# Two-layer graph network on eight cores: the first eight adjacency tiles lose their padded rows and join the one tensor

### Which function is being tuned?

```
# x (8192, 128) float32, adj (8192, 8192) int32 of 0 and 1
def gnn0(h, adj, W, b):
    a = (adj == 1).astype(h.dtype)
    return (einsum('ij,jf->if', a, h) / a.sum(axis=1, keepdims=True)) @ W.T + b

def gnn1(h, adj, W, a):
    wh = h @ W
    e = wh @ a[:128] + (wh @ a[128:]).T
    e = where(e > 0, e, 0.2 * e)
    e = where(adj > 0, e, -9e15)
    return elu(softmax(e, axis=-1) @ wh)

h = maximum(layernorm(x), 0);  x = x + gnn0(h, adj, W0, b0)
h = maximum(layernorm(x), 0);  x = x + gnn1(h, adj, W1, a1)
return x
```

### What was edited?

All 256 tiles become one input tensor without pads. The x parts keep theirs. The loads go to the same slots in the same order and are the same in number and size.

```diff
-PADDED = 8
-def two_layer_gnn(nc, x, first_adj, adj, rows, out):
+def two_layer_gnn(nc, x, adj, rows, out):
...
-    STEPS = PADDED + adj.shape[0]
+    STEPS = adj.shape[0]
...
-                    tile = first_adj[g] if g < PADDED else adj[g - PADDED]
-                    sp.dma_start(adj_in[:, g % ADJ_RING, lo:hi], tile[:, lo:hi]).then_inc(loaded, 16)
+                    sp.dma_start(adj_in[:, g % ADJ_RING, lo:hi], adj[g][:, lo:hi]).then_inc(loaded, 16)
...
-        in_maps.append({"in_x": np.concatenate(parts), "in_first_adj": np.pad(steps[:PADDED], ((0, 0), (0, 0), (0, PAD))),
-                        "in_adj": np.ascontiguousarray(steps[PADDED:]), **shared})
+        in_maps.append({"in_x": np.concatenate(parts), "in_adj": steps, **shared})
...
-    arrays = {k: in_maps[0][k] for k in ("in_x", "in_first_adj", "in_adj", "in_rows")}
+    arrays = {k: in_maps[0][k] for k in ("in_x", "in_adj", "in_rows")}
```

### What does the profiler show before the change?

How to read it: one execution, slowest core, us unless ns; L and a number is a source line. 1 busy time by engine, 2 the same in 40 slices (tenths; PEclk the granted TensorE clock), 3 DMA queues, 4 the chain that set the end, 5 groups by cost and what they waited for, 6 DMA issues and landing times. The chain is left out here.

```text
span 830.8 us, 14175 instructions; the slowest of 8 cores (828.0 to 830.8 us)
## 1 busy us (share of the span) xinstructions
PE 656.8 (79%) x5440; PEld 548.3 (66%) x5440; DVE 569.5 (69%) x1367; ACT 209.6 (25%) x455; POOL 25.8 (3%) x31
## 2 busy tenths in 40 slices
PE   4898656657669798896988879887888879877896
PEld 3797545545458677775867767666676758766785
DVE  6766547677676857767686676857657578667666
ACT  5574117678530200102020010201101020112222
POOL 0001000000000000000000000000000001100000
PEclk9899999999999899999999999899998999999999
DMA  9999999999999999999999999999999999999993
GB/s 280 336 339 343 337 334 336 343 343 333 335 316 317 334 334 332 345 338 339 342 338 332 338 335 339 335 339 343 336 342 334 344 338 338 343 339 342 333 330 109
DMA packets 38495, 273.86 MB, mean 330 GB/s; under 512 B 4273, under 2 KB 4658, under 8 KB 5554
## 3 DMA queue, kind: packets, MB, share of 16 engines
q1 hardware_dynamic: 38450, 273.30, 97.6%
HBM read 272.76 MB, written 0.52 MB: 329 GB/s over the span
## 5 line engine op out<-in xcount | busy, mean ns | idle before, releaser
L1014 PE MATMUL agg_ps<-h,eq 128*128 128x258 f16 x4032 | 507.2, 281 | 146.5 <-PEq L348 120.5
L1014 PEld LDWEIGHTS agg_ps<-h,eq 128*128 128x128 f16 x4032 | 393.7, 100 | 246.9 <-issue 156.1
L734 DVE TENSOR_SCALAR eq<-adj_in 128x2048 f16<-128x2048 int32 (+1 forms) x259 | 315.1, 1217 | 219.8 <-DMA adj_in<-in_adj 213.2
L1057 PE MATMUL strip_ps<-y,prob 128*128 (+1 forms) x1024 | 127.1, 277 | 6.3 <-issue 4.2
L1057 PEld LDWEIGHTS strip_ps<-y,prob 128*128 128x128 f32 x1024 | 119.5, 192 | 9.5 <-issue 6.1
L472 ACT ACTIVATE agg_raw<-agg_ps 128x258 f32<-128x258 f32 x63 | 23.7, 386 | 362.2 <-PE agg_ps L1014 360.7
L864 DVE SCALAR_TENSOR_TENSOR prob<-r_row,g_col,mask 128x1024 f32<-128x1024 f32 (+3 forms) x67 | 82.7, 1236 | 3.0 <-ACT g_col L543 0.8
L461 ACT ACTIVATE gt<-adj_in,cst 128x2048 uint8<-128x2048 int32 x32 | 63.3, 1997 | 47.0 <-DMA adj_in<-in_adj 47.0
L417 POOL TENSOR_TENSOR head<-head,a_and_b 128x512 f32<-128x512 f32 x16 | 20.1, 1262 | 682.0 <-DVE head L763 619.8
L763 DVE SCALAR_TENSOR_TENSOR head<-agg_raw,scale_deg,head 128x128 f32<-128x128 f32 x126 | 36.8, 347 | 1.5
L490 ACT ACTIVATE log_var<-mean_var,cst 128x4 f32<-128x4 f32 (+2 forms) x21 | 6.2, 297 | 118.8 <-DVE mean_var L772 118.8
(11 more groups left out here) (120 smaller groups left out, 227.4 us busy)
## 6 DMA issues: line engine op xcount, KB each, us to landing
adj_in<-in_adj SPq DMA_DIRECT2D x246, 1024.0 KB, 9.4
adj_in<-in_first_adj SPq DMA_DIRECT2D x8, 1024.0 KB, 22.5
head<-in_x SPq DMA_DIRECT2D x3, 1024.0 KB, 18.0
adj_in<-in_adj SPq DMA_DIRECT2D x3, 512.0 KB, 8.5
head<-in_x SPq DMA_DIRECT2D x1, 640.0 KB, 4.6
head<-in_x SPq DMA_DIRECT2D x1, 512.0 KB, 6.0
adj_in<-in_adj SPq DMA_DIRECT2D x2, 256.0 KB, 8.7
out_rows<-adj_in SPq DMA_DIRECT2D x2, 192.0 KB, 2.2
```

What stands on the lines that cost most here:

```text
L734: nc.vector.tensor_scalar(eq[:, g % EQ_RING, part], adj_in[:, g % ADJ_RING, part], 1.0, None, ALU.is_equal).then_inc(eq_made if g < CHUNKS ...
L1014: mm = nc.tensor.matmul(agg_ps[:, bank, 0:HW], rows, h[:, j, 0:HW], start=first, stop=last)
L1057: mm = nc.tensor.matmul(strip_out(i), prob[:, n % PROB_RING, i * P:(i + 1) * P], y[:, rows, :], start=(n == 0 and i % PER_BANK == 0), stop ...
```

### How fast was the old version?

| | before |
|---|---|
| median of 3 runs | 829.75 us (827.64 to 830.19) |
| profiled execution | 832.57 us |
| span of its slowest core (core 4) | 830.8 us |
| spans of all cores | 828.0 to 830.8 us |
| TensorE matmul busy | 656.8 us (79%) |
| VectorE busy | 569.5 us (69%) |
| ScalarE busy | 209.6 us (25%) |
| HBM read | 272.76 MB, 329 GB/s over the span with what is written |

### Faster or slower?

The edit hardly moved the run time (+0.33%).

| | before | changed |
|---|---|---|
| median of 7 runs | 830.19 us (827.64 to 831.31) | 833.4 us (832.01 to 834.74) |
| ratio, with its 95% interval | | 1.0033 (1.0021 to 1.0045) |
| profiled execution | 832.57 us | 833.4 us |
| spans of all cores in it | 828.0 to 830.8 us | 827.9 to 831.6 us |

1.0033 of 829.75 us is 2.7 us more. A caution on the two profiles: the profiled execution of before, 832.57 us, lies above all seven of its timed ones, so the two profiled spans differ by only 0.8 us. A loss of this size has to be looked for with many runs, and in the means of all cores.

The account below looks back on a forecast made before the run. The prediction took adjacency reads to bound the kernel. It added 0.5 us for unpadded tiles and a few tenths for a worse start to 829.75 us, forecasting 830.5 us, 827.3 to 834.6 us eight times in ten.

Parts of the forecast that it names:

- a slow start: First eight tiles: all cores and engines starting together, read at 280 GB/s in place of 336, ending at 834.8 us.
- the sum: Whole kernel: 829.75 us plus 0.5 us for unpadded tiles and a few tenths for a somewhat worse start, giving 830.5 us.
- The likeliest case: Whole kernel: time within 0.3% of the kernel before, chance 0.55.
- the side that had 0.31: Whole kernel: slower than before by over 0.3%, chance 0.31.
- The bound: Adjacency reads: DMA engines busy nine tenths or more at 316 to 345 GB/s, so any later byte lengthens the end.
- No loss at the start from rows without pads: First eight tiles: unpadded stretches average 339 GB/s against 345, 2% or 0.5 us on 25 us, within scatter.
- Only 8.4 MB at stake: First eight tiles: only their read rate can change, 8 x 1.05 MB, if the remaining stream keeps its rate.
- The strongest way to a slower end: First eight tiles: unpadded rows hit the same HBM parts together, 30.0 us in place of 25.0; no separate chance given.

### Why was the prediction right in its time range and wrong about what was at stake?

The changed kernel took 833.4 us, where 830.5 us was forecast with a range of 827.3 to 834.6; the change was +0.75 us by the forecast and +2.7 us by the ratio 1.0033 (1.0021 to 1.0045). The range held it, but by luck: its upper part stood for a slow start, which didn't come, and what filled it was a loss of another kind, for which the sum had no term. The likeliest case, within 0.3%, had 0.55, and the measured ratio lies just past it, on the side that had 0.31.

**The bound: right.** The prediction said that the reads set the time and that nothing hides a slower one. After the change the DMA engines are still busy nine tenths or more of the time in 38 of the page's 40 slices, and VectorE still waits 216.6 us for tiles. In the changed kernel run again the mean span of a core was 2.5 us longer (831.8 against 829.3 us), with the same loads, a lower read rate from 400 to 800 us (336.4 against 338.0 GB/s) and longer waits of VectorE for tiles (215.4 against 213.5 us in the mean of all cores).

**No loss at the start from rows without pads: right in the profiles.** The forecast read two stretches of 4 us at 352 and 326 GB/s without pads against two at 344 and 346 with them, and priced the difference at 0.5 us. The changed kernel read 275, 330 and 328 GB/s in the three stretches from 6 to 18 us, against 280, 295 and 344 with pads, and in the mean of all cores 309.4 against 304.2 GB/s from 6 to 18 us. With the pads put back into the one tensor the kernel still took 1.0036 (1.0023 to 1.0049) of the time before. The Trainium skill, "DMA: Bandwidth & Descriptors", section "Latency and other measured facts", tells of large power-of-two row pitches that cut the rate, and has tiles laid out contiguously as one cure. The trace agrees as far as it goes: contiguous tiles with rows of 8192 bytes were read at 348 and 350 GB/s in two stretches of the changed kernel. The pads aren't without any effect, though; their smaller part stands below.

**Only 8.4 MB at stake, "if the rest of the stream keeps its own" rate: this step failed.** The sum put a price on the first eight tiles alone and took the rate of the other 248 as given, although the prediction itself had noted that the place where they begin would move. The rest did not keep its time. The main cause of the measured loss is the size of the tensor that holds the stream, 256 tiles (268.4 MB) in place of 248 (260.0 MB). The kernel before, with the same loads, pads and offsets and only eight more tiles, never read, behind the last one, took 1.0036 (1.0025 to 1.0047) of its own time: the whole loss, with nothing else changed. The other way round, with the last eight tiles in a tensor of their own, no pads on any tile, and every other tile as far into its tensor as in the changed kernel, the kernel took 1.0013 (1.0001 to 1.0025) of the time before. All seven comparisons with 256 tiles or more in one tensor, the changed kernel's two among them, gave 1.0032 to 1.0038, with and without pads, with one tensor or two, with a gap of 1.31 MB and without. The three with 248 tiles and no pads gave 1.0013, 1.0016 and 1.0019, though the total of their inputs is that of the changed kernel, so the total isn't the cause.

**The strongest way to a slower end: its direction came, its mechanism did not.** It was that cores and engines which start together ask the same parts of HBM, which would hold the first 8.4 MB at 280 GB/s and end at 834.8 us. In the trace of the changed kernel the first 60 us, within which the first eight tiles landed, ran at 318.0 GB/s in the mean of the cores, against 316.5 before, and the first 400 us at 333.9 against 333.8. What there was to see came later, in single executions that scatter by about as much as the effect: in the changed kernel run again the stretch from 400 to 800 us had 336.4 GB/s against 338.0, which is 1.6 / 338 x 400 = 1.9 us, and 336.3 with the unread tail alone.

**The pads have a smaller part that depends on the size.** With 248 tiles in the large tensor, leaving them out gave 1.0019 (1.0007 to 1.0031) and, once more, 1.0016 (1.0006 to 1.0027): 1.3 to 1.6 us, half of the loss, where the forecast had put 0.5 us on them. The traces of the two have 309.9 and 304.0 GB/s from 6 to 18 us against 304.2 with pads, so this part isn't seen at the start either. With 256 tiles, with and without pads come out alike. The two parts don't add up, then: from the changed kernel, a smaller large tensor alone gives back half, and the pads alone nothing. Leaving out the pads also makes the small tensor 8.4 MB in place of 9.7 MB, which was not varied by itself; whether the pads act through the pitch of the rows or through that size stays open.

**What stays open: why the size matters.** No run here shows where a tensor lies in HBM. That a larger tensor, or what lies behind it, is put in another place, where the streams of the cores get in each other's way a little more, would fit a loss without any change in the loads, but it is an inference. Sizes other than 248 and 256 tiles were not tried, apart from 1.31 MB more than 256, which took the same time (1.0032 and 1.0036), so the runs show two levels and not where between them the step lies. The Trainium skill, "HBM Reference", section "Specifications (TRN2)", gives an effective share of about 358 GB/s to each core of a pair that shares a stack. The 338 GB/s from 400 to 800 us lie 6% under it; no run here had one core of a pair idle, so it isn't shown that this share is the limit.

### What carries over to other kernels?

In a kernel whose DMA engines are busy from end to end, the sizes of the inputs can be part of the tuning even where no load changes: here 8.4 MB that nobody reads cost 0.36%. So when tensors are merged or split, the bytes in each are a change of their own, to be tried by themselves with an unread tail, before the rows that moved are blamed. A difference of 0.3% can't be read from one profile of each kernel; the spans of all cores over many runs, and one variant that changes nothing but the suspect, can settle it.

### What did the runs show that was not expected?

- The size of an input has a price with all loads, pads and offsets unchanged: 1.0036 (1.0025 to 1.0047) for 256 tiles against 248.
- What the pads of eight tiles are worth depends on that size: 1.0019 and 1.0016 without them at 248 tiles; at 256 tiles 1.0035 to 1.0036 with them and 1.0032 to 1.0038 without.
- The loss doesn't show where the loads changed: in the first 400 us of single executions the rates of before, of the changed kernel run again and of the unread tail are 333.8, 333.5 and 333.8 GB/s, in the next 400 us 338.0, 336.4 and 336.3.
